# Last causal attention of an eight-layer kernel: another order of the q and k tiles, waits by tile, fills of the first head pair spread, projection two units later

## What was changed

The tiles of a pair are numbered so that even ones are queries and odd ones keys: q0, k0, q1, k1, and so on. There is one semaphore for stacked query tiles and one for stacked key tiles, in place of one for even and one for odd tiles; the first score of each query tile q of a pair (in head s = 0) waits for q + 1 query and q + 1 key tiles of that pair, where before the first score of the pair waited for all eight. A block's first mix waits for the value tile q, not for the last one. Of the first pair's fills, five (q0, k0, v0, q1, k1) stay ahead of the first score; the other seven are placed one to each of units 0 to 6. The projection of a pair is placed three units after its last "weigh" rather than one. The number of instructions of each kind on the data stays as it was.

```diff
--- before.py
+++ after.py
@@ -1608,11 +1608,14 @@
 
     blocks = [(p, q, s) for p in range(8) for q in range(NC) for s in range(2)]
     n_units = 4 * len(blocks)
-    order = [("fill", 0, tile) for tile in range(FILLS)] + [("score", 0, 0)]
-    late = []
-    for n in range(n_units + 6):
+    order = [("fill", 0, tile) for tile in (0, 1, QK_TILES, 2, 3)] + [("score", 0, 0)]
+    first = [4, 5, QK_TILES + 1, 6, 7, QK_TILES + 2, QK_TILES + 3]
+    projections = {}
+    for n in range(n_units + 8):
         b, i = n // 4, n % 4
-        side, late_now = late, []
+        side = projections.pop(n, [])
+        if n < len(first):
+            side.append(("fill", 0, first[n]))
         if 1 <= b <= len(blocks):
             q = blocks[b - 1][1]
             keys = 4 * (q + 1)
@@ -1626,8 +1629,7 @@
                 side.append(("weigh", b - 1, 0))
                 p, q, s = blocks[b - 1]
                 if q == NC - 1 and s == 1:
-                    late_now.append(("project", p, 0))
-        late = late_now
+                    projections[n + 3] = [("project", p, 0)]
         if n < n_units:
             p, q, s = blocks[b]
             local = 4 * (2 * q + s) + i
@@ -1657,11 +1659,11 @@
     S_BANKS = 5
     SIDE_BANKS = 7 - S_BANKS
     RING = 5
-    names = ("scored part_max raw_max halved split stacked_even stacked_odd maxed exped bank_filled copied_v copied_s mixed totalled inverted weighed")
+    names = ("scored part_max raw_max halved split queries_stacked keys_stacked maxed exped bank_filled copied_v copied_s mixed totalled inverted weighed")
     tiles = [("q_parts", [P, 2, 2, T], F16), ("k_low", [P, 2, 2, T], F16), ("probs", [P, 2, 4, T], F32), ("probs_t", [P, RING, CH], F32),
              ("staged", [P, 2, CH], F32), ("halves", [P, 2, 2, CH], F16), ("tops", [P, 2, 4], F32), ("raw", [P, 2], F32), ("neg_max", [P, 2], F32), ("total", [P, 16, 4], F32), ("sums", [P, 2, 4], F32),
              ("inv", [P, 2, 4], F32), ("shares", [P, 2, CH], F32), ("z", [P, 2, 16, P], F32)]
-    with phase(nc, names, tiles) as (scored, part_max, raw_max, halved, split, stacked_even, stacked_odd, maxed, exped, bank_filled, copied_v, copied_s, mixed, totalled,
+    with phase(nc, names, tiles) as (scored, part_max, raw_max, halved, split, queries_stacked, keys_stacked, maxed, exped, bank_filled, copied_v, copied_s, mixed, totalled,
                                      inverted, weighed,
                                      q_parts, k_low, probs, probs_t, staged, halves, tops, raw, neg_max, total, sums, inv, shares, z):
 
@@ -1712,13 +1714,9 @@
 
             return max(0, kt - 4 * blocks[b][1])
 
-        stacked = (stacked_even, stacked_odd)
-        PAIR_LANDED = 16 * (2 * 4 + 2 * 8)
-
-        def stacked_through(n):
-
-            tiles = range(n % QK_TILES % 2, n % QK_TILES + 1, 2)
-            return PAIR_LANDED * (n // QK_TILES) + 16 * sum(4 if t < 4 else 8 for t in tiles)
+        def is_query(tile):
+
+            return tile % 2 == 0
 
         with nc.Block() as block:
             @block.tensor
@@ -1732,7 +1730,7 @@
 
                         pe.wait_ge(weighed, b)
                     if m == 0:
-                        wait_copied(pe, ("fill", p, FILLS - 1))
+                        wait_copied(pe, ("fill", p, QK_TILES + q))
                     wait_copied(pe, ("turn", b, 2 * m))
                     wait_copied(pe, ("turn", b, 2 * m + 1))
                     for half in range(2):
@@ -1752,10 +1750,10 @@
                         c = chunk_index[(n, j)]
                         if c >= S_BANKS:
                             pe.wait_ge(exped, c - S_BANKS + 1)
-                        if j == 0 and q == 0 and s == 0 and n % 4 == 0:
-
-                            for sem in stacked:
-                                pe.wait_ge(sem, PAIR_LANDED * (p + 1))
+                        if j == 0 and s == 0 and n % 4 == 0:
+
+                            pe.wait_ge(queries_stacked, 64 * (NC * p + q + 1))
+                            pe.wait_ge(keys_stacked, 128 * (NC * p + q + 1))
                         w = width(n, j)
                         t = 4 * q + n % 4
                         q_tile = q_parts[:, p % 2, s, P * t:P * (t + 1)]
@@ -1780,8 +1778,8 @@
                             p, tile = e[1:]
                             if tile < QK_TILES:
 
-                                w = (wq if tile < 4 else wk)[:, P * p:P * (p + 1)]
-                                mm = pe.matmul(bank, w, k.xn(tile % 4), start=True, stop=True)
+                                w = (wq if is_query(tile) else wk)[:, P * p:P * (p + 1)]
+                                mm = pe.matmul(bank, w, k.xn(tile // 2), start=True, stop=True)
                             else:
                                 for a in range(4):
                                     mm = pe.matmul(bank[:, P * a:P * (a + 1)], k.xn_tile(4 * (tile - QK_TILES) + a),
@@ -1811,7 +1809,7 @@
 
             def fill_column(p, tile):
 
-                n = 8 * (tile // 4) + p
+                n = 8 * (tile % 2) + p
                 return pair_columns[:, n:n + 1]
 
             def before_fill(eng, p):
@@ -1831,7 +1829,7 @@
                         n = QK_TILES * p + tile
                         wait_copied(pool, ("fill", p, tile))
                         if n >= 2:
-                            pool.wait_ge(stacked[n % 2], stacked_through(n - 2))
+                            pool.wait_ge(queries_stacked if is_query(tile) else keys_stacked, (64 if is_query(tile) else 128) * (n // 2))
                         high, low = halves[:, n % 2, 0, :], halves[:, n % 2, 1, :]
                         pool.tensor_copy(high, staged[:, n % 2, :]).then_inc(halved, 1)
                         pool.wait_ge(halved, n + 1)
@@ -1846,18 +1844,19 @@
                         if tile == 0:
                             before_fill(sp, p)
                         sp.wait_ge(split, n + 1)
-                        tokens = slice(CH * (tile % 4), CH * (tile % 4 + 1))
+                        tokens = slice(CH * (tile // 2), CH * (tile // 2 + 1))
+                        landed = queries_stacked if is_query(tile) else keys_stacked
                         for s in range(2):
                             high, low = (halves[64 * s:64 * s + 64, n % 2, a, :] for a in range(2))
-                            if tile < 4:
+                            if is_query(tile):
                                 places = [(q_parts[0:64, p % 2, s, tokens], high), (q_parts[64:P, p % 2, s, tokens], low)]
                             else:
                                 places = [(t[64 * half:64 * half + 64, p % 2, s, tokens], piece)
                                           for t, piece in ((k_high, high), (k_low, low)) for half in range(2)]
                             for place, piece in places:
-                                sp.dma_start(place, piece).then_inc(stacked[n % 2], 16)
-                for sem in stacked:
-                    sp.wait_ge(sem, PAIR_LANDED * 8)
+                                sp.dma_start(place, piece).then_inc(landed, 16)
+                sp.wait_ge(queries_stacked, 64 * NC * 8)
+                sp.wait_ge(keys_stacked, 128 * NC * 8)
 
             @block.scalar
             def _(act):
```

## The program it belongs to

```python
def _L3_attn_ref(x, Wq, bq, Wk, bk, Wv, bv, proj):
    B, S, E, H, Dh = (2, 256, 128, 16, 64)
    b, s, e = x.shape                      # here 1, 2048, 128
    q = jnp.einsum('bse,hde->bhsd', x, Wq) + bq[None, :, None, :]
    k = jnp.einsum('bse,hde->bhsd', x, Wk) + bk[None, :, None, :]
    v = jnp.einsum('bse,hde->bhsd', x, Wv) + bv[None, :, None, :]
    causal = jnp.triu(jnp.ones((s, s), bool), 1)
    scores = jnp.einsum('bhsd,bhtd->bhst', q, k) / scale
    scores = jnp.where(causal[None, None], -jnp.inf, scores)
    att = jax.nn.softmax(scores, axis=-1) / scale
    z = jnp.einsum('bhst,bhtd->bhsd', att, v)
    z = z.reshape(b, s, h * dh)            # heads and tokens are not swapped back first
    return z @ proj

# the whole: eight layers, each added to x; the one of the change is the seventh
x = x + _L3_attn_ref(_layernorm(x, axis=-1), L3_attn_Wq, L3_attn_bq, ...)
x = x + _L3_ffn_ref(_layernorm(x, axis=-1), L3_ffn_gate_w, ...)
```

## Baseline

| | before |
|---|---|
| time, median of 3 | 3259.86 us (3256.57 to 3260.28) |
| profiled execution: its time | 3253.9 us |
| profiled execution: its span | 3252.1 us |
| TensorE matmul (PE) busy | 2869.0 us, 88% of the span |
| VectorE (DVE) busy | 2033.5 us, 63% |
| ScalarE (ACT) busy | 1741.0 us, 54% |
| GpSimd (POOL) busy | 340.9 us, 10% |
| last attention: first fill, first score, start of the last projection's weights (8th) | 1749.0 us, 1787.3 us, about 2870 us |

### Profiler output for the unedited kernel

The page is one execution under the profiler, slowest core; times in us unless marked ns, Lnnn a source line. Parts: engine busy times, 40 slices in busy tenths (PEclk is TensorE's granted clock), DMA queues, the critical chain, the costliest instruction groups (busy, mean ns, idle before and its releaser), DMA issues. The chain is left out here.

```text
span 3252.1 us, 43690 instructions
## 1 busy us (share of the span) xinstructions
PE 2869.0 (88%) x15334; PEld 1310.0 (40%) x15334; DVE 2033.5 (63%) x3714; ACT 1741.0 (54%) x3498; POOL 340.9 (10%) x311
## 2 busy tenths in 40 slices
PE   6489999999989779878745999999999999969999
PEld 3222323223324444444223554545545455434444
DVE  4499999999918646744551767666676666732222
ACT  5226666666666645654412756566665665722222
POOL 0420000000004203310001100101001010003000
PEclk9779999999999999999976999999999999979999
DMA  0222010000001001000033101101011010042000
GB/s 22 90 39 30 10 22 1 1 1 1 1 22 52 2 27 52 2 8 10 1 94 72 40 11 29 40 1 40 11 30 40 1 40 1 1 129 53 1 1 13
DMA packets 70893, 84.69 MB, mean 26 GB/s; under 512 B 13674, under 2 KB 56084, under 8 KB 70164
## 3 DMA queue, kind: packets, MB, share of 16 engines
q1 hardware_dynamic: 65364, 74.56, 9.9%
q10 hardware_dynamic: 5312, 7.34, 0.7%
HBM read 52.23 MB, written 4.26 MB: 17 GB/s over the span
## 5 line engine op out<-in xcount | busy, mean ns | idle before, releaser
L960 DVE TENSOR_REDUCE tops<-psum 128x1 f32<-128x512 f32 x960 | 606.7, 684 | 61.6 <-PE psum L890 58.1
L936 ACT ACTIVATE probs_t<-psum 128x1024 f32<-128x1024 f32 x512 | 498.1, 1021 | 269.5 <-PE psum L917 269.2
L1876 ACT ACTIVATE probs<-psum,neg_max,unscale_l3a 128x512 f32<-128x512 f32 (+3 forms) x640 | 452.2, 713 | 114.6 <-DVE neg_max L1922 112.8
L1913 DVE TENSOR_REDUCE tops<-psum 128x1 f32<-128x512 f32 (+2 forms) x576 | 351.3, 619 | 164.7 <-PE psum L1767 161.6
L1794 PE MATMUL psum<-mats,probs 128*128 128x128 f32 x2176 | 336.1, 278 | 13.9 <-ACT probs L1876 4.7
L890 PE MATMUL psum<-ks_l1a,qs_l1a 96*128 96x512 bf16 x960 | 334.8, 388 | 3.7 <-DVE tops L960 3.7
L1794 PEld LDWEIGHTS psum<-mats,probs 128*128 128x128 f32 x2176 | 254.2, 141 | 177.9 <-issue 61.4
L1742 PE MATMUL psum<-probs_t,scratch 128*64 128x512 f32 (+3 forms) x1280 | 313.3, 555 | 4.9 <-ACT probs_t L1890 3.9
L917 PE MATMUL psum<-qs_l1a,ks_l1a 99*128 99x512 bf16 x1024 | 305.2, 381 | 0.9 <-ACT probs_t L936 0.4
L906 PE MATMUL psum<-probs_t,scratch 128*32 128x512 f32 x2048 | 272.7, 605 | 0.6 <-ACT probs_t L936 0.6
L1763 PE MATMUL psum<-scratch,q_parts 128*128 128x512 f16 (+3 forms) x640 | 225.8, 353 | 51.0 <-ACT probs L1876 35.7
(11 more groups left out here) (348 smaller groups left out, 4218.3 us busy)
## 6 DMA issues: line engine op xcount, KB each, us to landing
xpos<-in_const_xpos SPq DMA_DIRECT2D x8, 1024.0 KB
q_parts<-halves SPq DMA_DIRECT2D x128, 64.0 KB, 2.0
scratch<-halves SPq DMA_DIRECT2D x128, 64.0 KB, 2.0
k_low<-halves SPq DMA_DIRECT2D x128, 64.0 KB, 2.0
xe_l3f<-combine_dram SPq DMA_DIRECT2D x4, 2048.0 KB
w_l2f<-in_L_ffn_w ACTq DMA_DIRECT2D x2, 2048.0 KB, 12.0
up_l3f<-in_L_ffn_gate_upT SPq DMA_DIRECT2D x1, 4096.0 KB
qs_l1a<-pieces_dram SPq DMA_DIRECT2D x27, 128.0 KB
```

The costliest lines, as they stand in the source:

```text
L936: act.activation(probs_t[:, n % 4, :], k.psum[:, 2 * CH * (n % 2):2 * CH * (n % 2) + 2 * CH], ACT.Exp, scale=8.0 ** -0.5).then_inc(exped, 1)
L960: dve.tensor_reduce(tops[:, b % 2, m // NC, m % NC:m % NC + 1], ring_bank(e), AX.X, ALU.max)\
L1876: act.activation(probs[:, b % 2, n % 4, CH * j:CH * j + w], k.bank(c % S_BANKS, w), ACT.Exp, scale=unscale[:, h:h + 1], bias=neg_max[:, n ...
L1913: dve.tensor_reduce(tops[:, n % 2, j:j + 1], bank, AX.X, ALU.max).then_inc(part_max, 1)
```

## On the chip

Faster: a run takes 0.62% less time than it did.

The changed kernel took 3241.84 us (median of five, 3237.26 to 3242.69) against 3260.13 us before (median of five, 3256.57 to 3260.3): a ratio of 0.9938, with a 95% interval of 0.9926 to 0.9950, or 16 to 24 us less.

The account below looks back on a forecast made before the run. TensorE was taken to set the pace in the last attention. First score 24 us earlier, less 11.5 and 3, brings about 9.5 us; with 8.7 us at the projection, about 18 us: 3242 us, range 3231 to 3252.

Parts of the forecast that it names:

- How much earlier the first score comes: Start of the last attention: with one q and one k tile needed, the first score starts 24 us earlier.
- the first mis-sized term: Behind the first score: 11.5 us for fills and 3 us for staging are given back, so the start brings about 9.5 us.
- seven fills at a mostly low clock: Behind the first score on TensorE: four fills at 2.08 us and three at half of it, 11.5 us given back.
- a wait for staging: First pair: staging of the last tile waits for k1 landed and a free buffer, near 1773, 3 us more.
- the second mis-sized term: At the later projection: z is ready, so TensorE's 7 waits for it, 8.7 us in all, are won.
- the finer waits bring nothing there: Later pairs: their tiles are stacked long before they are read, so finer waits bring nothing.
- The loss that the prediction held against its gain: At the projections: turn copies held up 5 us in each of seven pairs, 35 us lost, 3277 us; chance of slower 0.03.

## Afterwards

### Why the prediction was right in its sum, and wrong in how it was made up

**The main cause.** The time fell because the first score of the last attention no longer waits for all eight q and k tiles, and seven of the first pair's twelve fills stand behind it: it starts 13.9 us after the first fill in place of 38.3 us. Of these 24.5 us, 16.5 are left at the end of the first pair of heads. The new start alone, with the projection left where it was, shortened the attention, measured from its first fill to the last weigh (the step that ends a pair), by 16.7 us, from 1113.8 to 1097.2 us; the later projection alone shortened the other seven pairs by 4.3 us, from 941.3 to 937.0. With both, the attention is 20.8 us shorter in the traces, and the kernel 16 to 24 us in the times (3260.1 to 3241.8 us). The prediction had 3242 us.

**How much earlier the first score comes.** It was forecast as 24 us, from 7.7 us of issuing 4 query and 8 key DMAs and about 2 us of landing; it was 24.5 us, with 7.6 us of issuing and 1.6 us from its end to the score. That it takes both the finer waits and the spread fills was shown by putting all twelve fills ahead of the first score again: it then started 30.2 us after the first fill, behind the last value fills on TensorE, which works through its list in order, and the attention took 6.9 us more than in the changed kernel. Even so 9.6 us were left at the end of the first pair, from the order of the tiles and the finer waits together. With all four query tiles ahead of the key tiles the first score started at 23.0 us, and the attention took 4.8 us more. The Trainium skill ("DMA: Bandwidth & Descriptors", Rules for kernel authors) advises to issue a DMA early, compute, and wait on its semaphore late. The trace agrees: TensorE's wait for the key tile fell from 13.7 to 7.4 us while the 48 DMAs of the first pair stayed, and from 1773 to 1777 us TensorE was busy throughout at a DMA share of 0.29 and 0.51.

**What is given back at the start: the first mis-sized term.** The prediction took 14.5 us off again, 11.5 for seven fills at a mostly low clock and 3 for a wait for staging (ScalarE's copy of a q or k tile), and so kept 9.5 us. Measured against the profiled execution of the kernel before, 7.9 us were given back and 16.5 kept. The old start ran once more, in the kernel with the later projection alone, where the end of the first pair came 171.5 us after the first fill in place of 172.6; against that one, 9.8 us were given back and 15.5 kept. Both are less than the 14.5 us of the forecast. The fills were cheaper: 2.02, 1.37, 1.05, 1.02, 1.08, 1.06 and 1.16 us in the trace, 8.8 us in all, since the low clock (0.50 of full speed) ended 3.3 us after the first score, and not four fills later. The waits of turns for staging were 4.0 us, the longest of them 2.7, near the 3 that were forecast. That makes 12.8 us, but only 9.4 of them show in the time from the first score to the end of the first pair (142.2 us, against 132.7 with all fills ahead). The trace with all fills ahead has a wait of 2.3 us for an exponential in that stretch that the changed kernel hasn't, and TensorE is busy for 130.7 us there in the changed kernel against 123.2, only 7.6 us more. So part of the fills and waits went where TensorE waited anyway; the forecast had counted them in full.

**The low clock at the start cost less than it looked.** With all fills ahead, no fill of the first pair stands behind the first score, as in the kernel before; it had the full clock from about 1 us after the first score, where before had it only after 9.4 us. It came to the end of the first pair 132.7 us after the first score, before 134.3 us. Eight more microseconds at half the clock cost about 1.6 us there. The kernel before with the later projection alone, whose start is the same, had the full clock after 2.7 us and took 132.4 us; between these two executions of one start, 6.7 us more at the low clock cost about 1.9 us. Longer rows took the place of waits in part: against the kernel with all fills ahead, TensorE was busy for 125.9 us in place of 123.2, and waited for the exponentials ahead of a turn 1.2 us in place of 2.3. What set the pace in that stretch was not tried by itself.

**The projection: the second mis-sized term.** The prediction counted all 8.7 us of TensorE's waits for z as won, on the ground that the work moved ahead of the projection needs no wait of its own. That step failed. The waits for z are gone in all pairs but the last, yet at the end of each of the first seven pairs TensorE now waits for a turn (a transposed tile of probabilities) that VectorE copies: 0.62 us in front of the projection at four of them, 1.08 us at the other three in front of the "share" (the matmuls that turn a block's inverse sums), 5.7 us in all, where the share waited 1.1 us in all before. VectorE comes to these copies only behind the weigh, which it used to do before the projection began. Pairs are shorter by 1.04 us and by 0.04 us in turn, 4.3 us in all; with the later projection alone in the kernel before it was 4.3 us again. 8.7 + 1.1 - 5.7 = 4.1 us comes near that.

**Later pairs.** That the finer waits bring nothing there was right: with the new start alone the seven other pairs took 941.2 us, as before. The loss that the prediction held against its gain, turn copies held up by 5 us in each pair, did not come; the new waits are 0.62 and 1.08 us long.

The two errors pulled in opposite directions, by luck: 7 us too little at the start (6 against the second execution of the old start) and 4.4 us too much at the projections. So the forecast of 18 us stood 3 us from the 20.8 us of the traces, and 3242 us nearer to the measured 3241.84 us than its parts deserved.

### What to carry to other kernels

When a first use waits for a whole set of tiles, count the issuing and landing of the one tile that it needs. Waiting for less kept 9.6 us here, with the tiles in a better order; the rest of the 16.5 us came only when the other tiles' fills were moved behind the first use as well, on the engine that works in order. Price what is moved at the rows of the stretch it goes to, and look for gaps there before adding it in full. A wait that vanishes from the list counts in full only if what moves into its place finds its own inputs ready: measure it by the period of the loop, not by the sum of its rows.

### What the runs showed of the hardware

The low clock at the start is not fixed by the code. The kernel before, and the same kernel with only the later projection, have the same start and stood still about as long before the first score (13.7 and 15.5 us), but in the one execution of each that was profiled the first was at the low clock for some 9.4 us after it and the second for some 2.7 us (from its first score at 1797.8). Busy time by stretch of the second:

```profile
1797.00:1799.00 2.00, 1.24 (x9) 0.96 (x10) 0.69 (x3) 0.15 (x1) 0.00 (x0) 0.50 0.09 18
1799.00:1801.00 2.00, 1.99 (x12) 1.01 (x10) 1.70 (x5) 1.66 (x6) 0.00 (x0) 0.63 0.00 0
1801.00:1803.00 2.00, 0.49 (x5) 0.51 (x6) 1.41 (x7) 1.47 (x6) 0.00 (x0) 1.00 0.00 0
```

It reached the end of the first pair 1.1 us sooner after its first fill. The Trainium skill ("TensorE: Matmul & The Clock Gate", Part 1) says that the number of matmuls run at the low clock differs from run to run of one kernel; these two traces agree, with 9.4 against 2.7 us.

The untouched code ahead of the attention varied more than the smaller of the two effects: the first fill started at 1749.0 to 1758.6 us in six executions. An effect of 4.3 us, that of the later projection alone, was lost in the times (ratio 0.9992, 0.9982 to 1.0001), and plain in the time of the seven later pairs, which agreed within 0.1 us between the kernels with the projection in the same place (941.2 and 941.3 us, and four times 936.9 to 937.0).
